# Maxima of the next blocks made two whole blocks ahead, their shift formed behind the ninth unit

**Trace summary.** How to read it: one execution, slowest core, us unless ns; L and a number is a source line. 1 busy time by engine, 2 the same in 40 slices (tenths; PEclk the granted TensorE clock), 3 DMA queues, 4 the chain that set the end, 5 groups by cost and what they waited for, 6 DMA issues and landing times.

```text
span 2320.1 us, 22327 instructions
## 1 busy us (share of the span) xinstructions
PE 1746.8 (75%) x9126; PEld 792.1 (34%) x9126; DVE 806.0 (35%) x1396; ACT 512.3 (22%) x757; POOL 332.0 (14%) x263
## 2 busy tenths in 40 slices
PE   5995777789999997766777776676676676676776
PEld 4663344446556542222222221222222222222232
DVE  6899999984413321100101110101101121122222
ACT  1222788885511020100011210100100000010010
POOL 1112677774420000000000000000000000000000
PEclk8998888888999999898898898888888989988988
DMA  6000222221050406999999999999999999999997
GB/s 167 1 1 18 74 61 61 61 61 32 29 135 1 179 39 273 418 425 425 425 425 425 408 424 425 425 421 425 425 425 425 425 388 425 425 425 425 425 422 305
DMA packets 125221, 649.66 MB, mean 280 GB/s; under 512 B 9864, under 2 KB 12948, under 8 KB 125119
## 3 DMA queue, kind: packets, MB, share of 16 engines
q1 hardware_dynamic: 123463, 645.87, 68.7%
q10 hardware_dynamic: 1656, 2.37, 0.4%
HBM read 640.37 MB, written 3.98 MB: 278 GB/s over the span
## 4 chain that ended last, share of the span: by engine, by line
DMA 44%; PE 34%; DVE 6%; issue 3%; ACT 2%; SPq 1%; POOL 0%; DVEq 0%; ACTq 0%
DMA arena<-in_L_ffn_w_dram 44%; PE ps L1873 7%; PE ps L1629 6%; PE ps L1540 5%; PE ps L1839 5%; PE ps L1591 3%; PE ps L1678 2%; DVE ps L1087 2%; PE ps L1741 1%; DVE arena L1128 1%; SPq L535 1%; PE ps L1706 1%; PE ps L1865 1%; PE ps L1555 1%; DVE arena L1137 1%
## 5 line engine op out<-in xcount | busy, mean ns | idle before, releaser
L1839 PE MATMUL ps<-arena 128*32 128x512 f32 x2304 | 334.4, 724 | 210.1 <-DMA arena<-in_L_ffn_w_dram 207.9
L1873 PE MATMUL ps<-arena 128*32 128x384 f32 x3072 | 338.9, 593 | 162.9 <-DMA arena<-in_L_ffn_w_dram 162.8
L1540 PE MATMUL ps<-arena 125*97 125x313 f32 x640 | 220.4, 492 | 64.1 <-DVE arena L1128 61.6
L1873 PEld LDWEIGHTS ps<-arena 128*32 128x32 f32 x3072 | 104.4, 128 | 379.8 <-DMA arena<-in_L_ffn_w_dram 207.3
L594 POOL TENSOR_TENSOR arena<-arena 125x626 f32<-125x626 f32 x160 | 221.1, 1411 | 48.4 <-ACT arena L713 32.5
L1354 DVE SCALAR_TENSOR_TENSOR arena<-ps,arena 125x384 f32<-125x384 f32 x160 | 98.8, 618 | 365.8 <-PE ps L1741 363.4
L1839 PEld LDWEIGHTS ps<-arena 128*32 128x32 f32 x2304 | 75.8, 125 | 421.7 <-DMA arena<-in_L_ffn_w_dram 230.4
L1295 DVE RECIPROCAL arena<-ps 128x1 f32<-128x1 f32 x8 | 1.3, 168 | 499.4 <-PE ps L1706 499.4
L636 POOL COPY arena<-arena 128x384 f32<-128x384 f32 x14 | 7.6, 571 | 1168.0 <-PE ps L1839 853.1
L1540 PEld LDWEIGHTS ps<-arena 125*97 125x97 f32 x640 | 111.9, 187 | 158.7 <-DVE arena L1128 65.5
L722 ACT ACTIVATE ps<-arena 125x626 f32<-125x626 f32 x160 | 124.9, 781 | 55.9 <-DVE arena L1128 35.9
(11 more groups left out here) (240 smaller groups left out, 1612.9 us busy)
## 6 DMA issues: line engine op xcount, KB each, us to landing
arena<-in_L_ffn_w_dram SPq DMA_DIRECT2D x382, 1536.0 KB, 15.7
arena<-in_x_dram SPq DMA_DIRECT2D x2, 3360.0 KB
arena<-al_dram SPq DMA_DIRECT2D x16, 313.0 KB, 3.9
arena<-row_dram SPq DMA_DIRECT2D x16, 312.5 KB, 3.8
arena<-row_dram SPq DMA_DIRECT2D x16, 273.4 KB, 4.4
out_dram<-arena SPq DMA_DIRECT2D x5, 672.0 KB
arena<-in_L_ffn_phi_dram SPq DMA_DIRECT2D x1, 3072.0 KB, 28.0
arena<-in_L_ffn_w_dram SPq DMA_DIRECT2D x4, 768.0 KB, 22.3
```

Of the source, the lines that this page charges most:

```text
L1540: last = m.matmul(OUTB[:, f, :], H1[:, k, b % HEADS, :], PR[u % 3][:, HS2 * f:HS2 * f + HS2], start=(k == 0), stop=(k == NT - 1))
L1839: last = m.matmul(ps[32 * q:32 * q + 32, j, :], XGS[:, k, q, PSLOT * b:PSLOT * b + 32], w[q][:, 512 * j:512 * j + 512], start=(u == 0), st ...
L1873: last = m.matmul(ps[32 * q:32 * q + 32, 3 + f, 0:HALF], HTS[:, 2 * k + j, q, PSLOT * b:PSLOT * b + 32], w[q][:, D * j + HALF * f:D * j + ...
```

**Starting point.**

| what | us |
|---|---|
| median of 3 runs (2320.78 to 2323.22) | 2322.72 |
| the profiled execution's own time | 2322.07 |
| its span in the trace | 2320.1 |
| stretch 360 to 380, VectorE / ScalarE / TensorE / GpSimd busy | 19.41 / 16.39 / 14.79 / 15.68 |
| stretch 440 to 460, the same | 18.48 / 17.43 / 15.72 / 14.84 |
| granted TensorE clock in the two stretches, share of full speed | 0.91 and 0.84 |
| the first layer's products by the counts | 241.74 to 550.93 |

**Task.**

```python
h = (x @ W).reshape(n, heads, out_c)
al_s = jnp.einsum('nhc,hc->nh', h, a_src)
al_d = jnp.einsum('nhc,hc->nh', h, a_dst)
e = jax.nn.leaky_relu(al_s[src] + al_d[dst], NEG_SLOPE)
m = jax.ops.segment_max(e, dst, num_segments=n)
ex = jnp.exp(e - m[dst])
z = jax.ops.segment_sum(ex, dst, num_segments=n)
alpha = ex / (z[dst] + 1e-16)
msg = h[src] * alpha[:, :, None]
out = jax.ops.segment_sum(msg, dst, num_segments=n)
```

**Patch.** The maxima of a block are made in the 10 units two blocks ahead of it: two steps in each of the first two units, then one in each of the next six, so that the last step stands behind the eighth product. Before, five of the ten steps were made in the second half of the block ahead of that. The transposes of maximum and sums move from behind the fifth gather to behind the eighth in blocks 0 to 13, and stay behind the fifth in the last two; `columns` comes one product after the unit of the transposes instead of two, and `row_out` one product after `columns`. GpSimd's `scaled` moves from behind the third to behind the sixth addition of a block, and `elu` from behind the ninth to behind the tenth product. Ahead of the first product 20 steps of maxima are made instead of 25.

```diff
+TURN_AT = [NT - 3] * (NBLK - 2) + [HT - 1] * 2
...
                     add(NT * b + k)
-                    if k == 2 and b >= 2:
+                    if k == HT and b >= 2:
                         scaled(b - 2)
...
-            for k in range(HT):
-                running_max(2, k)
             for b in range(NBLK):
                 for k in range(NT):
                     weighted(NT * b + k)
-                    if k < HT and b + 2 < NBLK:
-                        running_max(b + 2, k + HT)
-                    if k == HT + 1:
+                    if b + 2 < NBLK:
+                        if k < 2:
+                            running_max(b + 2, 2 * k)
+                            running_max(b + 2, 2 * k + 1)
+                        elif k + 2 < NT:
+                            running_max(b + 2, k + 2)
+                    if k == TURN_AT[b] + 1:
                         columns(b + 2)
-                    if k == HT + 2:
+                    if k == TURN_AT[b] + 2:
                         row_out(b + 2)
-                        if b + 3 < NBLK:
-                            running_max(b + 3, 0)
-                    if k >= HT + 3 and b + 3 < NBLK:
-                        running_max(b + 3, k - HT - 2)
-                    if k == NT - 2 and b >= 2:
+                    if k == NT - 1 and b >= 2:
                         elu(b - 2)
-                if b + 3 < NBLK:
-                    running_max(b + 3, HT - 2)
-                    running_max(b + 3, HT - 1)
...
                     gather(NT * b + k)
-                    if k == HT - 1:
+                    if k == TURN_AT[b]:
                         if b + 2 < NBLK:
                             turn_max(b + 2)
                         if b >= 1:
                             turn_z(b - 1)
-                    if k == HT + 1:
+                    if k == TURN_AT[b] + 1:
                         turn_rows(b + 2)
```

**Outcome.** Run time stayed within half a per cent, down by 0.34%.

The kernel after takes 2313.47 us (median of 7 runs, 2310.82 to 2316.80) against 2322.72 us before: a ratio of 0.9966, 95% interval 0.9956 to 0.9976. It became 9 us faster by the medians (8 us by the ratio), where about no change was forecast.

What follows compares the result with a forecast made beforehand. The prediction took VectorE to set the pace where the change acts. It summed -4.5 (start), +4 (block 13), +5 (transpose waits) and -2.5 us (block 14) to +2 us, forecasting 2325 us, range 2316 to 2334 us.

Steps and rivals of the forecast that it cites:

- VectorE sets the pace of the first layer: First layer: VectorE is busy 18.5 to 19.4 of each 20 us; the difference is passed on in full to the experts.
- Five steps of maxima leave the stretch ahead of the first product: Ahead of the first product about 4.5 us go; the same steps return in block 13, about 4 us.
- The wait for the transposes grows by 0.4 us a block: VectorE's wait for the transposed sums: one product instead of two stands before it, about +5 us in 13 blocks.
- Blocks 14 and 15 get 2.5 us back: Block 14: with scaling three units later, some 2.5 us of VectorE's idling behind ScalarE (1.95 and 3.01 us) come back.
- VectorE's work stays the same: Blocks of the first layer: VectorE's work is unchanged; the waits are left, +0.4 us a block, about +5 us in 13.
- the slower side: TensorE still behind, shift steps meet GpSimd more: 13 blocks lose about 1.1 us each, 2334 us; slower by over 0.2%: 0.32.

**Why the prediction was wrong.**

The forecast was 2325 us and no clear change; the kernel took 2313.5 us instead of 2322.7 us, 9 us less. Step by step (a block is one head and half of the destinations, and starts with VectorE's first product by the counts; 16 of them make the first layer):

- *VectorE sets the pace of the first layer, and what the layer gains or loses is passed on.* Held: the layer's last product ends 8.2 us earlier, the experts start 9.6 us earlier, and the span is 10.4 us shorter.
- *Five steps of maxima leave the stretch ahead of the first product (-4.5 us) and come back in block 13 (+4 us).* Held: -4.5 and +4.2 us.
- *The wait for the transposes grows by 0.4 us a block, since one product fewer stands ahead of it.* Held, reason included: from 0.72 to 1.07 us a block. In every block from 2 to 12 the transposes now start 0.41 us behind the last maximum, where TensorE had been up to 1.8 us behind, so part of what the missing product costs came back.
- *Blocks 14 and 15 get 2.5 us back, since GpSimd's scaling step no longer stops for rows from DRAM.* Right in direction and too small (3.9 us), but the reason carries only part of it. With the scaling step moved alone it stopped in neither of the two blocks, and they became only 1.0 us shorter.
- *"VectorE's work stays the same", so that of the 13 blocks only the waits are left, +5 us.* **This step failed**: the 13 blocks became 4.0 us shorter. The count of VectorE's instructions stays the same, their time doesn't. Two of them have all their operands in SBUF: the small shift step (on 125 x 5 values, one of those that form the shift from the maximum) and the ELU step (on 97 x 626 values). When they meet one of the additions with which GpSimd forms the scores, neither ends before that addition does: the shift step took 0.17 to 2.36 us, the ELU step 0.85 to 1.58 us in the kernel before. I had counted them at a fixed length, and named their meeting with GpSimd only as a way to the slower side. In blocks 2 to 12 they fell from 2.28 to 1.85 us a block together. The shift step met GpSimd in more blocks than before (10 of 11 against 8), as the slower side of the forecast had it, but never took longer than 1.28 us. The waits for scores went too (0.11 us a block). With the 0.35 us more of the other wait this gives -0.19 us. The period fell by 0.37 us; of the rest, 0.18 us a block, 0.07 us lies at the copy of the rows, behind which the next step now starts sooner, and the remainder is spread over several steps, none over 0.04 us.

The main cause of the gain that was not forecast: in the blocks that set the pace, VectorE loses less time to GpSimd than before, 0.43 us a block, which is more than the longer wait for the transposes costs. The new order puts the ELU step at the end of a block, behind the copy of the rows, where GpSimd's additions have run ahead and pause for 2.4 to 4.0 us. In the two traces the span fell by 10.4 us: 4.0 us in blocks 0 to 12, 3.9 us in the last two blocks, 0.3 us from the maxima that moved from the start into block 13, and 2.2 us behind the layer. That these meetings set the time of blocks 2 to 12 is shown by experiments. With the ELU step put back by one single product the kernel took 2328.4 us instead of 2313.5 us: its mean rose from 1.09 to 1.94 us in blocks 2 to 12 and the period by 0.77 us. In the traced executions, 18.2 us apart, this makes 9.0 us up to block 14; another 7.4 us lies in the last two blocks, where VectorE waited up to 3.75 us for TensorE, whose granted clock fell to 0.50, 1.2 of 2.4 GHz, from 520 to 532 us. With only the input of the small shift step moved from SBUF to PSUM in the kernel before, the step took 0.165 us everywhere and the kernel 0.9981 of the time.

No single part carries the gain. The scaling step moved alone in the kernel before left the time as it was (ratio 1.0007, 0.9998 to 1.0016): the last two blocks gained 1.0 us, and the shift step rose from 0.99 to 1.25 us. Scaling and ELU step moved together, without the new order, gave 0.9987, with 3.1 us of the 3.9 us in the last two blocks. About 0.8 us of these 3.9 us is one ELU step that now stands behind the last product, and VectorE's waits for scores fell from 13.6 to 9.6 us in the two blocks; why moving the ELU step shortens these waits too was not tried. The rest of the gain, about two thirds, needs the new order of maxima and shift. That order without the moved scaling step took 2364.8 us, as VectorE then waited 3.55 us a block for scores. The new order of maxima by itself, without the other two moves, was not run.

A smaller part lies behind the layer: the first 48 matmuls of the second layer's projection took 15.49 us on the chain that ended last, instead of 17.18 us, with a granted clock of 1.00 while they ran, against 0.90 before. These 1.7 us were in no step of the forecast.

**What to carry to other kernels.**

Before the work of the pacing engine is taken as constant, look at the least and the most that one instruction of each of its lines took: the line that spanned 0.17 to 2.36 us here was a meeting with another engine, and its place in the order was worth more than its work. Such a step did better here where the other engine pauses, and the small one with its input in PSUM. And a step that waits for a trip through DRAM has to move with whatever sends the trip off: here the same reordering was worth -9 us with it and +44 us without.

**What the runs showed of the hardware.**

A VectorE step on 125 x 5 values took 165 ns with its input in PSUM, in all 16 blocks, and 170 to 2355 ns with its input in SBUF beside GpSimd's additions of mostly 1.3 to 1.5 us; with two inputs in SBUF in another form it took 165 to 2371 ns. In the seven traces where its input lies in SBUF, each of the 83 shift steps over 0.2 us ends 0.02 to 0.03 us behind the end of one of GpSimd's instructions. In all eight traces, each of the 86 ELU steps over 0.92 us ends 0.66 to 0.67 us behind one. A step that waits can be held through a second addition: the shift step was in 3 of 16 blocks of the kernel before, and in 6 of 16 with the scaling step moved alone.

The Trainium skill's "SBUF — State Buffer", section "Who interferes with whom", names two SBUF inputs, and a mode that uses both ports, as what blocks against GpSimd, and one SBUF input or fewer outside the two-port modes as what doesn't. The runs agree with it for two SBUF inputs and for the input in PSUM; that the form with one SBUF input ran in a two-port mode is not shown by itself.
